# Expert rows gathered two chunks ahead into two buffers, between the first and second scatter-add

**Trace summary.** One profiled execution on the slowest core, in us unless ns is written; L12 is line 12 of the kernel. 1 busy time (PEld: TensorE's weight loads), 2 busy tenths in 40 slices (PEclk: granted clock), 3 DMA queues, 4 the chain that ended last, 5 costly groups with the idle time before them and its releaser, 6 DMA issues.

```text
span 769.4 us, 12862 instructions
## 1 busy us (share of the span) xinstructions
PE 621.2 (81%) x4070; PEld 338.9 (44%) x4071; DVE 568.8 (74%) x1283; ACT 230.3 (30%) x317; POOL 261.2 (34%) x199
## 2 busy tenths in 40 slices
PE   0578999999999999889376789797989887968700
PEld 0234554444445455444264455445454545635300
DVE  7988999999994779999975838465656664361478
ACT  4611111110112423343352414333333332221080
POOL 5722211122220034867745342525252515030212
PEclk9799999999999999999688989989998996998955
DMA  6790000000000552343554674939393939350479
GB/s 231 272 335 1 1 0 0 0 0 0 0 0 3 181 230 102 124 159 123 180 155 154 149 264 111 301 84 325 87 323 68 312 88 331 134 85 1 98 265 265
DMA packets 35154, 106.63 MB, mean 139 GB/s; under 512 B 8961, under 2 KB 9374, under 8 KB 35102
## 3 DMA queue, kind: packets, MB, share of 16 engines
q1 hardware_dynamic: 25054, 74.38, 26.2%
q0 software_dynamic: 8896, 27.38, 16.1%
q10 hardware_dynamic: 1152, 4.19, 1.6%
HBM read 72.27 MB, written 33.67 MB: 138 GB/s over the span
## 4 chain that ended last, share of the span: by engine, by line
PE 52%; DVE 25%; DMA 10%; issue 8%; POOL 3%; DVEq 1%; ACT 1%; POOLq 1%; ACTq 0%; SPq 0%
PE ps L1397 12%; DMA counts<-x_rows,ids 6%; PE ps L1620 5%; PE ps L1621 5%; PE ps L1622 5%; PE ps L1432 4%; PE ps L1433 4%; PE ps L1434 4%; PE ps L1564 2%; PE ps L1582 2%; PE ps L1583 2%; PE ps L1584 2%; DVE last_ends L1134 2%; POOL counts L500 2%; DVE wbuf L1047 2%
## 5 line engine op out<-in xcount | busy, mean ns | idle before, releaser
L969 DVE TENSOR_SCALAR wbuf<-early,src_f 128x1250 f16<-128x1250 f16 (+1 forms) x172 | 111.3, 647 | 7.2 <-issue 6.8
L1397 PE MATMUL ps<-wbuf 128*128 128x512 f16 x516 | 103.7, 356 | 15.1 <-DVE wbuf L970 14.9
L432 POOL TENSOR_TENSOR work<-work 128x1024 f16<-128x1024 f32 x19 | 40.4, 2128 | 217.8 <-ACT work L678 149.7
L547 POOL DMA_INDIRECT acc_rows<-work,ids_out x24 | 47.6, 1982 | 191.4 <-DVE work L1262 191.4
L1582 PE MATMUL ps<-counts,wbuf 128*128 128x336 f16 (+1 forms) x256 | 77.5, 308 | 17.7 <-issue 16.8
L1221 DVE SCALAR_TENSOR_TENSOR wbuf<-stage,wbuf 128x1024 f16<-128x1024 f32 x56 | 67.2, 1218 | 16.6 <-ACT wbuf L769 16.6
L1397 PEld LDWEIGHTS ps<-wbuf 128*128 128x128 f16 x516 | 47.4, 101 | 71.2 <-DVE wbuf L970 34.3
L1583 PE MATMUL ps<-counts,wbuf 128*128 128x336 f16 (+1 forms) x256 | 77.2, 307 | 0.0
L1584 PE MATMUL ps<-counts,wbuf 128*128 128x336 f16 (+1 forms) x256 | 77.1, 306 | 0.0
L1620 PE MATMUL ps<-wbuf,counts 128*128 128x512 f16 x192 | 76.8, 400 | 0.0
L1621 PE MATMUL ps<-wbuf,counts 128*128 128x512 f16 x192 | 76.6, 399 | 0.0
(11 more groups left out here) (276 smaller groups left out, 1134.6 us busy)
## 6 DMA issues: line engine op xcount, KB each, us to landing
stage<-wst_in SPq DMA_DIRECT2D x72, 512.0 KB, 5.5
t<-x_in SPq DMA_DIRECT2D x2, 4096.0 KB, 14.7
acc_rows<-work SPq DMA_DIRECT2D x10, 512.0 KB
x_rows<-work SPq DMA_DIRECT2D x10, 512.0 KB
wbuf<-b_in ACTq DMA_DIRECT2D x8, 512.0 KB
wbuf<-acc_rows SPq DMA_DIRECT2D x8, 512.0 KB, 5.7
out_dram<-t SPq DMA_DIRECT2D x4, 512.0 KB, 12.0
out_dram<-wbuf SPq DMA_DIRECT2D x4, 512.0 KB, 6.8
```

The lines of the kernel that those rows point to most:

```text
L969: v.tensor_scalar(onehots[:, u * OHW:u * OHW + w], iota16[:, 0:w], src_f[:, ds(k, 1)], None, ALU.is_equal)
L1397: ins = mm(count_ps[:, lo:lo + w], onehots[:, u * OHW + NP:(u + 1) * OHW], onehots[:, u * OHW + lo:u * OHW + lo + w], start=start, stop=Fa ...
```

**Old kernel.**

- median of 3 runs: 768.7 us (768.18 to 770.36)
- the profiled execution's own time: 771.08 us
- its span in the profile: 769.4 us
- mean granted TensorE clock: 0.912
- PE busy: 621.2 us (81%)
- DVE busy: 568.8 us (74%)
- ACT busy: 230.3 us (30%)
- POOL busy: 261.2 us (34%)
- HBM read, written: 72.27 MB, 33.67 MB
- software DMA queue (the indirect transfers): 27.38 MB, 16.1% of 16 engines

**Reference program.**

```python
x = x + gnn(layernorm(x), edge_index, W, b)      # x: 1250 x 1024
flat = layernorm(x)
topk_vals, topk_idx = top_k(flat @ router_w.T + router_b, 2)
topk_w = softmax(topk_vals)
for e in range(8):
    cw = sum(where(topk_idx == e, topk_w, 0.0), axis=-1)
    y = gelu(flat @ w1[e].T + b1[e])             # 1024 -> 512
    y = y @ w2[e].T + b2[e]                      # 512 -> 1024
    out = out + y * cw[:, None]
x = x + layernorm(out + flat) * ln_w + ln_b
```

**Modification.** There are two buffers for gathered rows instead of one: `gx0`, up to now used for the first chunk alone, and `gx`. Chunks alternate between them. The rows of chunk c+2 are gathered by GpSimd in chunk c, between the first and the second scatter-add. The combine weights of chunk c are gathered in chunk c, after the scatter-adds of chunk c-1 have landed, with the slot numbers that the scatter-adds of chunk c use; VectorE copies them within chunk c, after the low halves of the hidden activations, where it did so at the end of chunk c-1. GpSimd's loop covers two chunks per pass, and the last three chunks have code of their own. TensorE addresses the rows to be transposed by a register. `counts` and `early` become parts of one tensor, which makes the two buffers neighbours.

```diff
@@ -93,7 +93,10 @@
             return ctx.enter_context(nc.semaphore(name))
 
 
-        early = sb("early", [P, CT * D], F32)
+        rows_and_counts = sb("rows_and_counts", [P, CT * D + NT * NP * 3 // 4], F32)
+        early = rows_and_counts[:, 0:CT * D]
+        counts = rows_and_counts[:, CT * D:]
+        rows16 = rows_and_counts[:, 0:2 * CT * D].bitcast(F16)
         iota16 = early[:, 0:NP // 2].bitcast(F16)
         at = NP // 2
         zeros16 = early[:, at:at + P // 2].bitcast(F16)
@@ -104,7 +107,6 @@
         at += NP // 2
         ct_lo_8 = early[:, at:at + NP // 4].bitcast(F8)
         assert at + NP // 4 <= CT * D
-        gx0 = [early[:, i * D:(i + 1) * D] for i in range(CT)]
         ident = sb("ident", [P, P], F32)
         ident16 = sb("ident16", [P, P], F16)
         ones16 = sb("ones16", [P, P], F16)
@@ -133,7 +135,6 @@
         stage = sb("stage", [P, STAGES * D], F32)
         wbuf0 = sb("wbuf0", [P, 2 * PIECES * D], F16)
         wbuf1 = sb("wbuf1", [P, 2 * NT * D], F16)
-        counts = sb("counts", [P, NT * NP * 3 // 4], F32)
         ct_hi = counts[:, 0:NT * NP // 2].bitcast(F16)
         ct_lo = counts[:, NT * NP // 2:].bitcast(F8)
         step_from = counts[:, 0:NSTEP]
@@ -214,7 +215,7 @@
         ids_first = sb("ids_first", [P, len(FIRST)], I32)
         cw_next = sb("cw_next", [P, CT * NE], F32)
         cw_chunk = sb("cw_chunk", [P, CT * NE], F32)
-        gx = [counts[:, i * D:(i + 1) * D] for i in range(CT)]
+        gx0, gx = [[rows_and_counts[:, (b * CT + i) * D:(b * CT + i + 1) * D] for i in range(CT)] for b in range(2)]
         at = CT * D
         x4 = counts[:, at:at + DK * CH].bitcast(F16)
         at += DK * CH
@@ -489,7 +490,7 @@
 
 
             st4 = Steps(pool, pool_step4)
-            def gather_weights():
+            def gather_weights(ids):
                 for i in range(CT):
                     g.indirect_dma_start(out=cw_next[:, i * NE:(i + 1) * NE], out_offset=None, in_=cw_rows,
                                          in_offset=bass.IndirectOffsetOnAxis(ap=ids[:, i:i + 1].bitcast(U32), axis=0)
@@ -505,48 +506,53 @@
                 no = pool.value_load(chunk_at[0:1, ds(c, 1)], min_val=0, max_val=NE * CPE - 1)
                 st4.did(g.tensor_copy(into[:], slot_ids[:, ds(no * CT, CT)]))
                 st4.wait()
+                settle(pool)
 
             pool.wait_ge(x2_stored, 16 * NT + 16 * (NT - FIRST_TILES))
             pool.wait_ge(ids_in, 2 * 16)
             for i in range(len(FIRST), CT):
                 gather_first(i, ids, NT)
             pool.wait_ge(cw_stored, 16)
-            gather_weights()
+            gather_weights(ids)
             pool.wait_ge(table_loaded, 16)
             pool.wait_ge(chunks_done, 1)
             c_last = pool.value_load(last_chunk[:], min_val=NE - 1, max_val=MAXC - 3)
 
-            def chunk(c, first, last=False):
-                st4.enter(2 * c)
-                if not last:
+            def chunk(c, ahead=None, last=False):
+                if isinstance(c, int):
+                    st4.enter(0)
                     for i in range(CT):
-                        pool.wait_ge(gathered[i], 16 * c + 16)
-                    pool.wait_ge(cw_in, 16 * CT * (c + 1))
-                    settle(pool)
-                    chunk_ids(c + 1, ids)
-                    if not first:
-                        pool.wait_ge(x4_done, DK * c + DK)
-                        settle(pool)
+                        pool.wait_ge(gathered[i], 16)
+                    pool.wait_ge(cw_in, 16 * CT)
+                    chunk_ids(1, ids)
                     gather(gx)
-                    pool.wait_ge(cw_copied, c + 1)
-                    settle(pool)
-                    gather_weights()
-                if first:
                     add_lnb(NT - 2)
                     add_lnb(NT - 1)
+                    chunk_ids(0, ids_out)
                 else:
+                    st4.enter(2 * c if last else 2 * c + 1)
                     for i in range(CT):
                         pool.wait_ge(added[i], 16 * c)
                     pool.sem_inc(rows_added, 1)
-                if last:
-                    pool.sem_inc(last_adds, 1)
-                chunk_ids(c, ids_out)
+                    if last:
+                        pool.sem_inc(last_adds, 1)
+                    chunk_ids(c, ids_out)
+                    pool.wait_ge(cw_copied, c)
+                    settle(pool)
+                    gather_weights(ids_out)
                 for i in range(CT):
                     pool.wait_ge(y_ready, CT * c + (i + 1))
                     settle(pool)
                     g.indirect_dma_start(out=acc_rows, out_offset=bass.IndirectOffsetOnAxis(
                         ap=ids_out[:, i:i + 1].bitcast(U32), axis=0), in_=y_out[i], in_offset=None,
                         compute_op=ALU.add).then_inc(added[i], 16)
+                    if ahead is not None and i == 0:
+                        for k in range(CT):
+                            pool.wait_ge(gathered[k], 16 * c + 32)
+                        pool.wait_ge(x4_done, DK * c + DK)
+                        settle(pool)
+                        chunk_ids(c + 2, ids)
+                        gather(ahead)
                     if last and i:
                         pool.wait_ge(added[i - 1], 16 * c + 16)
                         pool.sem_inc(last_adds, 1)
@@ -554,10 +560,16 @@
                     pool.wait_ge(added[CT - 1], 16 * c + 16)
                     pool.sem_inc(last_adds, 1)
 
-            chunk(0, True)
-            with pool.Fori(1, c_last) as c:
-                chunk(c, False)
-            chunk(c_last, False, True)
+            last_1 = pool.value_load(over_i[0:1, 1:2], min_val=NE - 2, max_val=MAXC - 4)
+            last_2 = pool.value_load(over_i[0:1, 2:3], min_val=NE - 3, max_val=MAXC - 5)
+            chunk(0, gx0)
+            with pool.Fori(0, last_2 // 2) as pair:
+                chunk(pair * 2 + 1, gx)
+                chunk(pair * 2 + 2, gx0)
+            with pool.If(last_2 % 2):
+                chunk(last_2, gx)
+            chunk(last_1)
+            chunk(c_last, last=True)
 
 
             g.iota(out_no, [[P, NT]], base=0, channel_multiplier=1).then_inc(out_no_done, 1)
@@ -1183,7 +1195,9 @@
             st3.link(v.tensor_tensor(scan[:, 0, 0:NE], scan[:, 3, NE:], ranges2_f[:, 0, :], ALU.subtract))
             st3.link(v.tensor_copy(ranges2_f[:, 0, :], scan[:, 0, 0:NE]))
             v.tensor_copy(ranges2[:], ranges2_f[:]).then_inc(ranges2_done, 1)
-            st3.link(v.tensor_scalar(last_chunk[:], ranges2_f[:, 1, NE - 1:NE], -1.0, None, ALU.add))
+            for k, ap in enumerate((last_chunk[:], over_i[0:1, 1:2], over_i[0:1, 2:3])):
+                st3.did(v.tensor_scalar(ap, ranges2_f[:, 1, NE - 1:NE], -(k + 1.0), None, ALU.add))
+            st3.wait()
             first_turned(2)
 
             over_e = [1, MAXC, NE]
@@ -1245,6 +1259,8 @@
                     dve.wait_ge(gelu_done, c * FK + (FK + f + 1))
                     st4.link(v.tensor_copy(y_hi[:, fs], y32[:, fs]))
                     v.tensor_tensor(y_lo[:, fs], y32[:, fs], y_hi[:, fs], ALU.subtract).then_inc(y_lo_done, 1)
+                if not first:
+                    weights_of(c)
                 dve.wait_ge(cw_copied, c + 1)
                 dve.wait_ge(rows_added, c + 1)
                 if not last:
@@ -1270,7 +1286,6 @@
                     return
                 dve.wait_ge(y_ready, c * CT + CT)
                 v.tensor_copy(hold[:, 1:2], hold[:, 0:1]).then_inc(y_ready_b2, 1)
-                weights_of(c + 1)
 
             LINKS4 = FK
 
@@ -1561,8 +1576,9 @@
                     if j == 0:
                         pe.wait_ge(gathered[i], c * 16 + 16)
                     for h in range(2):
-                        ins = mm(x4_ps[j % 2][:, i * P:(i + 1) * P], gx[i].bitcast(F16)[:, h * D + j * P:h * D + (j + 1) * P],
-                                 ident16[:], start=(h == 0), stop=(h == 1), skip_group_check=True)
+                        at = c % 2 * (2 * CT * D) + ((2 * i + h) * D + j * P)
+                        ins = mm(x4_ps[j % 2][:, i * P:(i + 1) * P], rows16[:, ds(at, P)], ident16[:],
+                                 start=(h == 0), stop=(h == 1), skip_group_check=True)
                 ins.then_inc(x4_done, 1)
 
             def up(c, w_hi, w_lo, wide=CH, first=0):
```

**Outcome.** Slower: a run takes 0.99% more time than it did.

The changed kernel took 776.95 us (median of 4 runs, 774.63 to 778.65) beside 769.03 us for the kernel before (768.18 to 770.36). The ratio is 1.0099 with a 95% interval of 1.0062 to 1.0137: slower by about 1%, or 8 us.

The account below looks back on a forecast made before the run. The prediction took the landing of the next chunk's rows to hold TensorE in four chunks; 1 to 3 us gained in each, 4 to 12 us, less perhaps 2 for register addresses, taken as 6 net: 762.5 us, between 744 and 773.

Parts of the forecast that it names:

- What bounds the middle of the expert loop before: Mid expert loop: TensorE waits for the gather of the next chunk's rows, landing at 499.66 us; four such gaps.
- The gather of rows has a whole chunk to land: Expert loop: the change takes the rows off the chain of waits, giving their gather a whole chunk to land.
- The weights become the new wait: Before VectorE's next split: the wait for rows becomes one for combine weights, about 3 us later.
- The third scatter-add lands 8.6 us after its start: End of a chunk: starts at 481.81, issues in 1.54 us, lands perhaps 7 us later, at 490.4.
- strongest way to the other side: Row gather between scatter-adds delays third landing and weights 4 us more per chunk: 774 us; any slowdown over 0.3%: chance 0.23.
- From the landing to the weights, 11.6 us: After the landing: slot-number copy about 2 us, three weight gathers some 1.3 us each, landing 5.69 us after issue: 502.
- About 6 us of work is already done when the weights come: TensorE: transposes and first twelve down matmuls run at once, about 6 us that formerly followed the rows' landing.
- the gain with such a restart at 1 us per chunk and without it at 3: Four chunks: 3 us gained each at full clock, 1 if TensorE restarts slowly; together 4 to 12 us.
- Register addresses in the transposes cost 2 us: TensorE's transposes: register addressing takes back perhaps 2 us of the gain, an estimate from no row.

**Why the prediction was wrong.**

The forecast was 762.5 us, a gain of 6 us; measured were 776.95 us, a loss of 8 us. **The main cause of the loss is that the gather of a chunk's combine weights waits for the landing of the scatter-adds of the chunk before, and that the row gather, put between the first and second of these, stretches that landing to 13.3 to 14.65 us.** With the weights gathered ahead of that wait and nothing else changed, the kernel took 744.2 us, 33 us less; with only the row gather moved out from between the scatter-adds, to a place ahead of the first, it took 757.5 us, 19 us less.

- *What bounds the middle of the expert loop before.* Said: the landing of the next chunk's rows holds TensorE in four chunks. Right: TensorE waited 19.0 us for them there before the change, and with the row gather put behind the third scatter-add it waited 18.9 us again and the kernel took 773.0 us.
- *The gather of rows has a whole chunk to land.* Too generous, though the sum did not hang on it. It is issued from 469.05 and the transposes start at 489.31, 20 us, half a chunk, later. That still sufficed: no wait for rows is left in the chunks in question.
- *The weights become the new wait.* Right in kind: VectorE waited 27.8 us for them in four chunks, 7.5 us at most at a time, and TensorE 26.5 us for VectorE.
- *The third scatter-add lands 8.6 us after its start.* **This is the step that failed.** It measured 14.65 us, and 13.3 to 14.0 in the three chunks after. The figure came from a scatter-add that no gather was queued with; here the three row gathers had been issued between the first scatter-add and the second. With them issued ahead of the first, the third landed in 9.3 to 9.8 us, close to the forecast term, and the kernel took 757.5 us, 5 us less than the forecast. The prediction had named this case as its strongest way to the other side, a landing 4 us later and 774 us in the end, and in kind it is what happened; by its own sum, though, four times 4 us on top of 762.5 would be 778.5 and not 774.
- *From the landing to the weights, 11.6 us.* Too long: it was 6.9 us (from 492.16 to 499.05). The small gathers landed in 2.21 us and not in 5.69, and as the 5.69 run from the start of the third gather's instruction, the sum had counted its 1.3 us of issue twice. The two errors nearly cancel, 21.5 us in all from the start of the scatter-add to the weights, where 20.2 were forecast. That is luck: it kept the loss small.
- *About 6 us of work is already done when the weights come.* Overrated. In the first of the four chunks TensorE started 22.6 us after the third scatter-add, where it had started 17.9 us after it: 4.7 us later, not 3. From there to the next third scatter-add it took 18.9 us instead of 22.5: 3.5 us saved, not 6, since the slow clock moved along with the wait. After 7.35 us of idling TensorE again ran 512-column matmuls at 0.43 us, at a granted clock of 0.50, the level of 1.2 GHz, before it returned to 0.22 us, that of 2.4 GHz; so it did in all four chunks. The prediction had put the gain with such a restart at 1 us per chunk and without it at 3, and took a sum between the two. Minus 4.7 plus 3.5 gives 1.2 us lost in that chunk, and all four together lost 6.6. Of the 2.2 us between 1 us gained and 1.2 us lost, 1.7 are the later start and 0.5 the smaller saving.
- *Register addresses in the transposes cost 2 us.* No run shows this term: a group of six transposes takes 0.34 us before and after.

What counts is which transfers GpSimd had issued ahead of the third scatter-add. With the row gathers ahead of it and behind the first, it landed in 13.3 to 14.65 us; with the same gathers right behind it, issued while it was still in flight, in 9.2 to 9.4 us; with the gathers ahead of the first scatter-add, in 9.3 to 9.8 us. So gathers issued behind it did not delay it in this way. The Trainium skill, DMA: Bandwidth & Descriptors, section "Queues, rings and completion order", states that on each DMA engine descriptors are consumed in ring order. The traces agree, with 4 to 5 us for the rows in between. The Trainium skill, Perfetto Trace Analysis, section "DMA Instruction — SWDGE (GPSIMD)", says that the profile's end of such an instruction, an indirect DMA issued by GpSimd, is the end of descriptor generation and not of the transfer; here the row of the third scatter-add shows 1.56 us and the landing came after 14.65.

What stays open: how much of the remaining 9.3 us or more of landing is due to the loads of expert weights in the same stretch was not tried; in the last chunk but one, where no such loads run, the third scatter-add landed in 6.5 us in the kernel that gathers the rows ahead of the first one. The row gathers between the first and the second scatter-add also make the second start later, 4.0 us ahead of the third instead of 5.5 to 5.8; how much of the longer landing is due to that was not separated. Nor was it tried to let VectorE copy the weights later, behind the splits that TensorE waits for.

**What to carry to other kernels.**

When a prefetch moves earlier, look at what moves behind in exchange: here a 12 KB gather of weights, placed after a wait for landing because it shared the slot numbers, undid the look-ahead of 1.5 MB of rows. Count a transfer on an indirect queue from its landing with everything issued before it on that queue, and keep bulk transfers that nobody waits for soon out from between those that somebody does. Before counting work that can start sooner as gain, ask whether the engine still stops afterwards: here it did, and the slow restart was only moved.

**What the runs showed of the hardware.**

The third scatter-add of a chunk, 512 KB, landed 13.3 to 14.65 us after its start with 1.5 MB of row gathers issued between it and the first, 9.2 to 9.4 us with these gathers issued right behind it, and 9.3 to 9.8 us with them issued ahead of the first. In the last chunk but one, with no loads of expert weights beside it, it landed in 6.5 us. The three small gathers of combine weights, 12 KB in all, landed 2.2 to 2.4 us after the start of the last one when issued after that landing, and 8.0 to 8.8 us, in three of the four chunks, when issued behind a scatter-add still in flight.

TensorE's restart did not follow the length of its last pause alone. In the changed kernel, after pauses of 6.1 to 7.35 us, the first matmuls of 512 columns took 0.43 us (1.2 GHz) in all four chunks, and in the kernel before, after two or three pauses of up to 2.3 us with only two transposes between them, they did so too. In the kernel that gathers the rows ahead of the first scatter-add there was one pause per chunk. After 2.20 us the matmuls ran at 0.22 us (2.4 GHz) right after the first six transposes:

```profile
494.24 0.94 PE ps L1580 x6
495.17 0.27 PE ps L1636
495.45 0.22 PE ps L1637
```

After 2.73 us they did not:

```profile
529.53 0.94 PE ps L1580 x6
530.47 0.45 PE ps L1636
530.92 0.43 PE ps L1637
```

After 2.47 and 3.13 us they began at 0.22 us, then took 0.43 us for seven matmuls, and came back to 0.22 us.
